# Graph attention over eight cores: x pieces later in the queue, 1 MB adjacency transfers, quartered query scores

**Trace summary.** The page is one execution under the profiler, slowest core; times in us unless marked ns, Lnnn a source line. Parts: engine busy times, 40 slices in busy tenths (PEclk is TensorE's granted clock), DMA queues, the critical chain, the costliest instruction groups (busy, mean ns, idle before and its releaser), DMA issues.

```text
span 147.6 us, 3040 instructions; the slowest of 8 cores (146.5 to 147.6 us)
## 1 busy us (share of the span) xinstructions
PE 132.2 (90%) x1102; PEld 127.3 (86%) x1102; DVE 124.4 (84%) x303; ACT 97.1 (66%) x169; POOL 3.7 (2%) x13
## 2 busy tenths in 40 slices
PE   7979599999999998999999999999999999988500
PEld 7848599999899988999999998999999999988300
DVE  0566798699989799999999799999999996596570
ACT  4265965888777777876665769699999710920541
POOL 2000000000000000000000000000000000003030
PEclk9999999999999999999999999999999999999975
DMA  6799999999999999999999999999999930000112
GB/s 95 195 318 315 345 328 313 364 331 323 343 321 305 302 320 359 344 303 325 329 362 331 300 310 345 305 356 347 323 334 336 355 135 0 0 0 4 36 36 71
DMA packets 12399, 38.61 MB, mean 262 GB/s; under 512 B 1376, under 2 KB 2144, under 8 KB 12384
## 3 DMA queue, kind: packets, MB, share of 16 engines
q1 hardware_dynamic: 12384, 38.41, 80.0%
HBM read 37.88 MB, written 0.52 MB: 260 GB/s over the span
## 4 chain that ended last, share of the span: by engine, by line
PE 46%; DMA 23%; DVE 10%; SPq 7%; issue 5%; ACT 4%; POOL 2%; ACTq 0%; DVEq 0%; POOLq 0%
PE acc_a L647 26%; DMA adj<-adjT 23%; PE acc_b L647 19%; SPq L258 4%; SPq L244 3%; DVE wts L436 2%; ACT mask L305 2%; DVE wts L444 2%; POOL rstd L285 2%; DVE stats L568 1%; DVE x_all L544 1%; DVE x_all L561 1%; DVE x_acc L468 1%; PE acc_b L720 1%; ACT x_all L373 1%
## 5 line engine op out<-in xcount | busy, mean ns | idle before, releaser
L305 ACT ACTIVATE mask<-adj 128x1024 bf16<-128x1024 int32 (+1 forms) x65 | 66.6, 1033 | 21.5 <-DMA adj<-adjT 20.7
L647 PE MATMUL acc_a<-z_all,wts 128*128 128x129 f32 x640 | 75.3, 276 | 3.9 <-DVE wts L436 3.0
L647 PEld LDWEIGHTS acc_a<-z_all,wts 128*128 128x128 f32 x640 | 72.8, 192 | 5.8 <-issue 3.6
L436 DVE SCALAR_TENSOR_TENSOR wts<-r,u,mask 128x1024 f32<-128x1024 f32 (+1 forms) x50 | 60.7, 1238 | 6.2 <-ACT mask L305 5.5
L647 PE MATMUL acc_b<-z_all,wts 128*128 128x129 f32 x384 | 44.8, 276 | 0.6 <-DVE wts L436 0.5
L647 PEld LDWEIGHTS acc_b<-z_all,wts 128*128 128x128 f32 x384 | 43.6, 192 | 1.6 <-issue 0.8
L322 ACT ACTIVATE z_all<-x_all,z_all 128x128 f32<-128x128 f32 x64 | 24.0, 387 | 0.0
L444 DVE SCALAR_TENSOR_TENSOR wts<-r,u,mask 128x512 f32<-128x512 f32 x32 | 21.7, 746 | 2.7 <-ACT mask L305 2.7
L414 DVE SCALAR_TENSOR_TENSOR dot<-x_all,k_key 128x128 f32<-128x128 f32 x64 | 14.8, 288 | 1.4 <-DMA x_all<-x 1.3
L361 ACT ACTIVATE s_t<-acc_b 128x256 f32<-128x256 f32 (+2 forms) x4 | 1.3, 381 | 12.8 <-PE acc_b L710 12.8
L468 DVE TENSOR_TENSOR x_acc<-x_acc,x_all 128x1024 f32<-128x1024 f32 x6 | 7.3, 1220 | 0.0
(11 more groups left out here) (62 smaller groups left out, 50.0 us busy)
## 6 DMA issues: line engine op xcount, KB each, us to landing
adj<-adjT SPq DMA_DIRECT2D x64, 512.0 KB, 17.4
x_all<-x SPq DMA_DIRECT2D x16, 256.0 KB, 15.8
out<-x_all SPq DMA_DIRECT2D x2, 128.0 KB, 1.8
out<-x_all SPq DMA_DIRECT2D x1, 192.0 KB, 2.4
wa_t<-WTa SPq DMA_DIRECT2D x1, 65.0 KB, 1.8
w_in<-W SPq DMA_DIRECT2D x1, 64.0 KB, 16.5
out<-x_all SPq DMA_DIRECT2D x1, 64.0 KB, 2.3
```

The source lines that it names most:

```text
L305: return nc.scalar.activation(mask[:, i % MASK_SLOTS, lo:hi], adj[:, i % ADJ_SLOTS, lo:hi], ACT.Relu, scale=OPEN)
L436: return nc.vector.scalar_tensor_tensor(out=wts[:, i % W_SLOTS, lo:hi], in0=r[:, lo:hi], scalar=u[:, i:i + 1], in1=mask[:, i % MASK_SLOTS, ...
L647: return nc.tensor.matmul(acc(c, t), lhs, z_all[:, j, :], start=j == START[c] and place(c, t)[1] == 0, stop=j == END[c] - 1, skip_group_ch ...
```

**Old kernel.**

- time, median of 3 runs: 149.72 us (149.31 to 149.96)
- the profiled execution's own time: 149.38 us
- its span, slowest core: 147.6 us (cores 146.5 to 147.6)
- PE busy: 132.2 us, 90%
- DVE busy: 124.4 us, 84%
- ACT busy: 97.1 us, 66%
- chain that ended last: PE 46%, DMA 23%, DVE 10%, SP queue 7%
- bytes moved: 38.61 MB, 260 GB/s over the span
- adjacency transfers: 64 of 512 KB, median 17.4 us from issue to landing

**Reference program.**

```python
Wh = h @ W
s_key, s_qry = Wh @ a1, Wh @ a2
e = leaky_relu(s_qry[:, None] + s_key[None, :], 0.2)
attention = softmax(where(adj > 0, e, -1e9), axis=1)
x = layernorm(h + elu(attention @ Wh))
```

**Patch.** Seven things move. x pieces of chunks 1 to 4 stand one to three steps later in SP's queue, and their scores and one of the PE matmuls (`spread`) follow. Adjacency of steps 20 to 41 and 48 to 59 comes in pairs, 1 MB for each transfer with 8 KB in a row for each partition (the host lays the pairs out so), and both slots of a pair have to be free first. The load of W and a goes from SP's queue to ACT's. The query scores come as four matmuls of 256 columns, and `spread(0)` is behind the first of them. The first weights are made straight from `r`, with its limit set to 2^96 and applied behind them for that half. The first half mask is made with `is_gt`. Seven matmuls on ones go into steps 1 to 7.

```diff
@@ -18,10 +18,10 @@
 NC = len(CHUNKS)
 
 
-X_PIECES = [(0, 0, 4, -1), (0, 4, 8, -1), (1, 0, 4, 1), (1, 4, 8, 2)]
-X_PIECES += [(2, 4 * k, 4 * k + 4, (6, 8, 9)[k]) for k in range(3)]
-X_PIECES += [(3, 4 * k, 4 * k + 4, 14 + 2 * k) for k in range(4)]
-X_PIECES += [(4, 4 * k, 4 * k + 4, (30, 32, 34, 36, 37)[k]) for k in range(5)]
+X_PIECES = [(0, 0, 4, -1), (0, 4, 8, -1), (1, 0, 4, 4), (1, 4, 8, 5)]
+X_PIECES += [(2, 4 * k, 4 * k + 4, (8, 10, 11)[k]) for k in range(3)]
+X_PIECES += [(3, 4 * k, 4 * k + 4, (17, 19, 20, 22)[k]) for k in range(4)]
+X_PIECES += [(4, 4 * k, 4 * k + 4, (32, 34, 36, 37, 38)[k]) for k in range(5)]
 X_COUNT = [sum(piece[0] <= c for piece in X_PIECES) for c in range(NC)]
 DOT_SLOTS = 4
 MERGE_LAG = 6
@@ -34,20 +34,24 @@
 FULL = 48
 PAIRS = (NB - FULL) // 2
 BY_TILE = 2
+
+DOUBLED = [*range(20, 42, 2), *range(FULL, NB - 4, 2)]
 UNITS = [(0, 2), (2, 4), (4, 7), (7, 8)]
 NU = len(UNITS)
 STORE_ORDER = [0, 1, 2, 3]
 WARM = (5, 4, 4)
+
+FILLED = range(1, T)
 SLOPE = 0.8
 OPEN = 2.0 ** 96
 FLOOR = -82.0
-LIMIT = 2.0 ** 95
+LIMIT = OPEN
 EPS = 1e-5
 TINY = 2.0 ** -100
 
 
-SCORE_AFTER = {2: [2], 4: [3], 8: [4], 10: [5], 11: [6], 16: [7], 18: [8], 20: [9], 22: [10],
-               32: [11], 34: [12], 36: [13], 38: [14], 39: [15]}
+SCORE_AFTER = {4: [2], 5: [3], 8: [4], 10: [5], 11: [6], 17: [7], 19: [8], 21: [9], 23: [10],
+               33: [11], 35: [12], 37: [13], 38: [14], 39: [15]}
 ARGS_AFTER = {6: 1, 14: 2, 25: 3, 42: 4}
 SUM_AFTER = {12: 1, 24: 2, 27: 3, 29: 4, 40: 5, 43: 6, 45: 7}
 X_FOLD_AFTER = 47
@@ -55,7 +59,7 @@
 BASE_AFTER = 52
 MERGE_AFTER = {END[c] + MERGE_LAG - 1: c for c in range(1, NC - 1)}
 
-SPREAD_AFTER = {4: 1, 11: 2, 22: 3, 39: 4}
+SPREAD_AFTER = {5: 1, 12: 2, 23: 3, 40: 4}
 
 EXP_AFTER = {START[c] - 1: c for c in range(1, NC)}
 X_LESS1_AFTER = 50
@@ -154,6 +158,7 @@
         k_key_ps = spare[:, 0:D]
         x_mean_ps = spare[:, 0:D]
         spread_ps = spare[:, P:2 * P]
+        fill_ps = (acc_a if in_a[1] else acc_b)[:, 2, 0:P]
 
         st_ps = [acc_b[:, i, 0:3 * P].rearrange("p (t d) -> p t d", d=P) for i in range(2)]
         h_ps = [bank[:, 0:3 * D].rearrange("p (t d) -> p t d", d=D) for bank in (acc_b[:, 2, :], spare)]
@@ -167,6 +172,14 @@
         def acc(c, t):
             bank, k = place(c, t)
             return (acc_a if in_a[c] else acc_b)[:, bank, k * E:(k + 1) * E]
+
+        def slot_of(i):
+
+            return (i - 1 if i - 1 in DOUBLED else i) % ADJ_SLOTS
+
+        def landed(i):
+
+            return 16 * len([j for j in range(i + 1) if j - 1 not in DOUBLED and slot_of(j) == slot_of(i)])
 
         def chunk_of(i):
             return next(c for c in range(NC) if i < END[c])
@@ -237,8 +250,6 @@
 
         @block.sync
         def _(sp):
-            sp.dma_start(wa_t[:, :], WTa).then_inc(s_wa, 16)
-
             def load_x(k):
                 c, lo, hi, _ = X_PIECES[k]
                 sp.dma_start(x_all[:, START[c] + lo:START[c] + hi, :], x[k, :, :, :]).then_inc(s_x[k], 16)
@@ -246,16 +257,22 @@
             load_x(0)
             load_x(1)
             for i in range(NB):
+                if i - 1 in DOUBLED:
+                    continue
+                size = 2 if i in DOUBLED else 1
                 for k, (_, _, _, before) in enumerate(X_PIECES):
-                    if before == i:
+                    if before in range(i, i + size):
                         load_x(k)
                 if i == NB // 2:
                     sp.dma_start(w_in[:, :], W).then_inc(s_w, 16)
                 if i == ADJ_SLOTS:
                     sp.wait_ge(s_wts, 1)
-                if i >= ADJ_SLOTS:
-                    sp.wait_ge(s_mask, i - ADJ_SLOTS + 1)
-                sp.dma_start(adj[:, i % ADJ_SLOTS, :], adjT[i, :, :]).then_inc(s_adj[i % ADJ_SLOTS], 16)
+                if i + size > ADJ_SLOTS:
+                    sp.wait_ge(s_mask, i + size - ADJ_SLOTS)
+                slot = slot_of(i)
+                sp.dma_start(adj[:, slot:slot + size, :],
+                             adjT[i:i + size, :, :].rearrange("b p q -> (b p q)").rearrange(
+                                 "(p b q) -> p b q", p=P, b=size)).then_inc(s_adj[slot], 16)
 
             rows = out.rearrange("(p t) d -> p t d", t=T)
             for n, (lo, hi) in sorted(enumerate(UNITS), key=lambda unit: STORE_ORDER.index(unit[0])):
@@ -288,6 +305,7 @@
         @block.scalar
         def _(act):
 
+            act.dma_start(wa_t[:, :], WTa).then_inc(s_wa, 16)
             act.wait_ge(s_ones, 1)
             nc.scalar.activation(f[:, 0:1], ones[:, 0:1], ACT.Exp)
 
@@ -299,7 +317,7 @@
 
             def masks(i, lo=0, hi=NQ):
 
-                act.wait_ge(s_adj[i % ADJ_SLOTS], 16 * (i // ADJ_SLOTS) + 16)
+                act.wait_ge(s_adj[slot_of(i)], landed(i))
                 if i >= MASK_SLOTS:
                     act.wait_ge(s_wts, i - MASK_SLOTS + 1)
                 return nc.scalar.activation(mask[:, i % MASK_SLOTS, lo:hi], adj[:, i % ADJ_SLOTS, lo:hi],
@@ -324,7 +342,7 @@
 
             for half in range(2):
                 q = slice(half * HQ, half * HQ + HQ)
-                act.wait_ge(s_sq, half + 1)
+                act.wait_ge(s_sq, 2 * half + 2)
                 act.wait_ge(s_g, 1)
                 nc.scalar.activation(r[:, q], sq_ps[half], ACT.Exp, scale=SLOPE, bias=g_bias[:, :]).then_inc(s_re, 1)
                 if half == 0:
@@ -473,15 +491,23 @@
             exponents(0)
 
             dve.wait_ge(s_adj[0], 16)
-            after(nc.vector.tensor_scalar(mask[:, 0, 0:HQ], adj[:, 0, 0:HQ], OPEN, 0.0, ALU.mult, ALU.max))
-
-            for half in range(2):
+            after(nc.vector.tensor_scalar(mask[:, 0, 0:HQ], adj[:, 0, 0:HQ], 0.0, OPEN, ALU.is_gt, ALU.mult))
+
+            def limit_r(half):
                 q = slice(half * HQ, half * HQ + HQ)
-                dve.wait_ge(s_re, half + 1)
                 nc.vector.tensor_scalar(r[:, q], r[:, q], LIMIT, None, ALU.min).then_inc(s_r, 1)
-                dve.wait_ge(s_r, half + 1)
-                dve.wait_ge(s_bu, 1)
-                half_weights(0, half)
+
+
+            dve.wait_ge(s_re, 1)
+            dve.wait_ge(s_bu, 1)
+            half_weights(0, 0)
+            dve.wait_ge(s_re, 2)
+            limit_r(1)
+            dve.wait_ge(s_r, 1)
+            half_weights(0, 1)
+            dve.wait_ge(s_wts_half, 1)
+            limit_r(0)
+            dve.wait_ge(s_r, 2)
             chunk = 0
             for i in range(NB - 5):
                 if i < FULL and chunk_of(i) != chunk:
@@ -666,10 +692,12 @@
                 nc.tensor.matmul(spread_ps, sk_max[:, c:c + 1].to_broadcast([P, P]), ident[:, :],
                                  start=True, stop=True).then_inc(s_spread, 1)
 
-            def query_scores(half):
+            def query_scores(quarter):
+                half, at = quarter // 2, quarter % 2 * (HQ // 2)
                 pe.wait_ge(s_kqc, 1)
                 pe.wait_ge(s_xq, half + 1)
-                nc.tensor.matmul(sq_ps[half], k_qry[:, :], xq_t[:, half * HQ:half * HQ + HQ],
+                nc.tensor.matmul(sq_ps[half][:, at:at + HQ // 2], k_qry[:, :],
+                                 xq_t[:, half * HQ + at:half * HQ + at + HQ // 2],
                                  start=True, stop=True).then_inc(s_sq, 1)
 
             pe.wait_ge(s_const, 1)
@@ -682,6 +710,8 @@
             query_scores(0)
             spread(0)
             query_scores(1)
+            query_scores(2)
+            query_scores(3)
             keep_warm(WARM[2])
 
             for i in range(FULL):
@@ -692,6 +722,8 @@
                         pe.wait_ge(s_merge, c - 1)
                     if c == 1:
                         pe.wait_ge(s_re, 2)
+                if i in FILLED:
+                    nc.tensor.matmul(fill_ps, ones[:, :], ones[:, :], start=True, stop=True)
                 for t in range(T):
                     wait_for_weights(i, t)
                     last = product(c, i, t, wts[:, i % W_SLOTS, t * P:(t + 1) * P])
@@ -779,7 +811,10 @@
         for i in range(FULL, NB):
             q = slice(tiles_of(i)[0] * P, tiles_of(i)[0] * P + HQ)
             steps.append(np.concatenate([whole[j][:, q] for j in blocks_of(i)], axis=1)[None])
-        return np.ascontiguousarray(np.concatenate(steps))
+        steps = np.ascontiguousarray(np.concatenate(steps))
+        for i in DOUBLED:
+            steps[i:i + 2] = steps[i:i + 2].transpose(1, 0, 2).reshape(2, P, NQ)
+        return steps
 
     def pieces(x_own):
         parts = [x_own[START[c] * P:END[c] * P].reshape(P, CHUNKS[c], D) for c in range(NC)]
```

**Estimate beforehand.** Order of arrival was to set the pace to about 55 us, then PE's fixed work from step 22: 149.7 less 0.4 (start), less 0.8 (faster pairs), plus 0.4 (step 20) gave 148.9 us, range 147.4 to 150.3.

**Outcome.** New time over old: 1.0053, so slower.

The changed kernel takes 150.44 us in the median of 20 runs (149.63 to 151.39), beside 149.61 us for the kernel before: a ratio of 1.0053, with a 95% interval of 1.0033 to 1.0074. It is slower by half a per cent. The forecast was 148.9 us.

The account below looks back on a forecast made before the run.

Parts of the forecast that it names:

- Only step 22 counts: From 55.73 us PE runs nearly without a gap to the end, so only bringing step 22 forward, and small gaps behind, can win.
- The cost of a pair: Adjacency pairs: usable only when the second block has landed, so the first comes 1.6 us later, 512 KB at 324 GB/s.
- 0.4 us at step 20: Step 20: of the pair's 1.6 us delay, the x piece and earlier start give back 1.2; the sum adds 0.4 us.
- the way in which the forecast might fail: If pairs move no faster, step 38 has its weights 1 us late and the time is 150.6 us; slower had chance 0.20.
- Faster pairs, 0.8 us: Steps 20 to 41: larger transfers may move faster, estimated at 0.5 to 1 us; the sum takes off 0.8 us.
- The earlier start of the stream, 0.4 us: Front of SP's queue: without the load of W and a, all transfers start and land some 0.4 us sooner.
- PE 0.8 us earlier in the head: Head: PE starts perhaps 0.8 us earlier, but transfers take most of that back before step 20.
- fall into waits: Steps 1 to 7: the added fill matmuls on ones were to fall into PE's waits; no cost stood in the sum.
- the later x pieces: SP's queue: moving x pieces later helps steps 1 to 3 and 20 to 21, by 0.8 us for each 256 KB piece.

**Why the prediction was wrong.**

The forecast was 148.9 us, and the changed kernel took 150.44 us, 1.0053 of the kernel before. The main cause of the measured loss is that adjacency comes in pairs, and most of all the pair of steps 38 and 39. A transfer of 1 MB gives its first 512 KB free only when the second has landed too. The first of the two steps comes later by the time of one block, and at step 38 nothing is left to take that up. Put alone into the kernel before, this one pair made it 1.05% slower (0.52 to 1.58%), which is 1.5 us; the mean span of a core rose from 148.82 to 150.61 us. With all of the change but its pairs the mean span was 148.76 us: no loss was left.

**Why step 38.** DVE has its heaviest stretch there: weights of four steps, the last two pieces of x to score, a greatest score and a sum of x, 9.05 us from the start of the mask of step 38 to the weights of step 41. Behind it each core runs to its end in the same 44.53 us. On nearly all cores of the kernel before, of the kernel after and of four of the six experiments the last product ended 53.6 us after that mask began. With most of the sum of x left out, the changed kernel needed 52.65 us and took 1.0007 (0.9972 to 1.0042) of the kernel before, where with the whole sum it takes 1.0053; the mean span of a core fell from 147.84 to 146.88 us.

**Only step 22 counts: the step of the prediction that failed.** The prediction took PE to run from step 22, at 55.73 us, to the end without a stop that matters, so that only what brings step 22 forward could win or lose time. In the kernel before, PE needed 79.40 to 80.32 us from there to its last product, depending on the core, while from the mask of step 38 it was 53.55 to 53.69 us on all of them. DVE's stretch behind step 38 set the end before the change too, and the chain of waits of the kernel before showed it: it leaves PE at 89.08 us for 2.43 us of DVE.

**The cost of a pair, sized at the wrong step.** The sum so charged the pairs with 0.4 us at step 20 and nothing at step 38, where one pair alone costs 1.5 us. It also took the earlier start off twice: the 0.4 us at step 20 are 1.6 us for the second block less 0.8 us for a piece of x less 0.4 us for the start, and the sum subtracts the start once more. At step 38, which has no piece taken from ahead of it, the prediction's own terms, 1.6 us less 0.4 us less 0.8 us for faster pairs, make it 0.4 us late, and the time 150.1 us. The lateness of step 38 was left to the way in which the forecast might fail, "1 us late" and 150.6 us, at a chance of 0.20 (1.6 us less 0.4 us would be 1.2 us and 150.9 us). What happened is near to that: the mask of step 38 starts 0.72 us later in the median of the cores, and the time is 150.44 us. But the condition put on it, that the pairs move no faster, didn't hold; they did move a little faster, and it came all the same. At step 20 the pair, and a PE that came later from the head, put PE back by 0.23 us at step 22, and by 0.11 us at step 36; that term was nearly right and of no weight. With steps 38 to 41 single and the other pairs kept, on a chip with slower transfers, the pair of steps 36 and 37 set the end in place of the pair of step 38, and the kernel stood at 1.0019 (0.9990 to 1.0047).

**Faster pairs, 0.8 us: the right sign, by luck, and somewhat too large.** The prediction compared a stretch with x at 324 GB/s with one without x at 339 GB/s, and took the difference as a sign that larger transfers move faster. No row of the profile spoke of the size of an adjacency transfer: all of it came in 512 KB. Between 50 and 86 us, where the pairs land, the changed kernel moved 332 GB/s and the kernel before 326.5, which is 0.6 us over 36 us. On another chip the changed kernel, with the load of W and a back in SP's queue and without the seven matmuls on ones, moved 325.5 GB/s; the changed kernel without pairs moved 320.5 there (again 0.6 us), and the kernel before with one pair 324 (0.2 us). The DMA engines were busy for the whole stretch before and after (a share of 0.99 to 1.01), so no idle time was there for a larger transfer to fill. The Trainium skill (DMA: Bandwidth & Descriptors, section Bandwidth) has the rule to batch transfers to 1 MiB or more, measured with the neighbouring core idle; it gives a limit of about 358 GB/s for each core where both cores of a memory stack stream. In this case the kernel before moved 91% of that limit and the changed kernel 93%.

**The earlier start of the stream, 0.4 us: right.** With only the load of W and a moved to ACT's queue, the kernel before took 0.9969 of its time (0.9946 to 0.9992), 0.5 us less. The 1.5 us that the pair of step 38 costs, less this 0.5 us and less the 0.2 to 0.6 us of the faster pairs, make a loss of 0.4 to 0.8 us; 0.8 us were measured. The sum is a rough one, as its terms come from two chips.

**PE 0.8 us earlier in the head: wrong, and without effect.** W and a landed 3.9 us after their issue in place of 1.8 us; on ACT's queue the load is issued at the same moment as the first x (0.74 us) and not ahead of it. The first product came at 12.7 us in place of 11.3 us. The Trainium skill (the same page, section Issuing engines are not separate DMA queues) says that transfers issued from several engines run on the same DMA engines and interleave; the trace agrees, as far as the longer landing of these 65 KB shows it. Nor did the seven matmuls on ones fall into waits: PE ran from 14.1 to 25.4 us without a gap, 0.22 us for each of them. But the transfers set the pace to step 20, as the prediction said, and taken back, the load and the matmuls left the changed kernel at 1.0096 (1.0060 to 1.0131), no faster for its early PE.

**What stays open.** Without any pair the change should have been faster than the kernel before by its earlier start, and it took 1.0024 (0.9991 to 1.0056). It could be 0.1% faster within that interval. By the mean span of a core it was 0.06 us faster, where the earlier start alone had brought 0.44 us on the other chip; so some 0.4 us are lost to something else in the change. What that is, the later x pieces among it, was not separated. The changed kernel itself wasn't timed on the chip where this was measured.

**What to carry to other kernels.**

Where many transfers in flight keep the DMA engines busy all the time, a larger transfer buys little rate (0.5 to 1.7% here for twice the size) and delays the first half of its data by the time of the second; make single transfers for the steps behind which a chain has no slack, and for those just ahead of them. To find such a step before a change, look in the profile for one whose start has the same distance to the end on all cores (here 53.55 to 53.69 us from step 38, but 79.40 to 80.32 us from step 22). Charge a delay there, and count each gain once. A rate read from two stretches that differ in what they carry says nothing on the size of a transfer.

**What was not expected of the hardware.**

A load of 65 KB took about twice as long from the idle queue of ACT as from the front of SP's queue, 3.1 to 4.2 us in five profiles against 1.8 to 2.3 us in three, with other transfers now starting beside it; and it still paid, as it freed 0.44 us at the front of the stream. Cores of the same chip differ in when step 38 lands by 1.3 us in the kernel before (81.56 to 82.82 us) and by 1.1 us after (82.03 to 83.12 us), and the slowest of them makes the time. The two chips of the experiments differ by 1.2% on the kernel before, 149.59 and 151.45 us.
